# Two narrow diagonal blocks in one bank: 36 steps a round instead of 40, with another split of the value tiles and another order of the maximum units

**Trace summary.** How to read it: one execution, slowest core, us unless ns; L and a number is a source line. 1 busy time by engine, 2 the same in 40 slices (tenths; PEclk the granted TensorE clock), 3 DMA queues, 4 the chain that set the end, 5 groups by cost and what they waited for, 6 DMA issues and landing times.

```text
span 4725.3 us, 106866 instructions
## 1 busy us (share of the span) xinstructions
PE 4393.2 (93%) x41345; PEld 2614.2 (55%) x41345; DVE 2950.4 (62%) x3987; ACT 2828.1 (60%) x6419; POOL 815.2 (17%) x832
## 2 busy tenths in 40 slices
PE   4899999999999998999989999999999999999775
PEld 3455555555555555557845555555555555544664
DVE  3776876678666866672056678666876677775000
ACT  2467766676666755673246676666766677667211
POOL 3010001110111024400023320333023300110012
PEclk9799999999999999999989999999999999999888
DMA  5122224332332323324534332333233322220543
GB/s 169 40 73 65 36 59 95 74 70 46 95 78 70 63 82 105 105 53 149 189 85 117 91 74 54 89 111 78 46 96 90 103 52 49 60 60 29 170 155 120
DMA packets 238771, 406.97 MB, mean 86 GB/s; under 512 B 29324, under 2 KB 153484, under 8 KB 225164
## 3 DMA queue, kind: packets, MB, share of 16 engines
q1 hardware_dynamic: 235192, 391.76, 32.2%
q0 software_dynamic: 3072, 8.39, 0.6%
HBM read 264.25 MB, written 121.50 MB: 82 GB/s over the span
## 4 chain that ended last, share of the span: by engine, by line
PE 80%; DVE 8%; issue 4%; ACT 3%; DMA 3%; SPq 1%; POOL 1%; another core or an unknown queue 0%; ACTq 0%; DVEq 0%; POOLq 0%
PE ps_acc L828 24%; PE ps_r L779 22%; PE ps_p L802 11%; PE ps_r L865 5%; DVE part_max L1027 5%; PE ps_r L912 5%; PE ps_p L901 4%; ACT probs L673 3%; PE ps_r L869 2%; PE ps_r L873 2%; PE ps_r L785 2%; PE ps_p L808 2%; DVE xl L989 1%; DMA hid_f<-rows_by_expert 1%; PE ps_r L859 1%
## 5 line engine op out<-in xcount | busy, mean ns | idle before, releaser
L1027 DVE TENSOR_REDUCE part_max<-ps_p 128x2 f32<-128x1024 f32 (+3 forms) x2560 | 2615.5, 1060 | 1102.1 <-PE ps_p L802 861.4
L673 ACT ACTIVATE probs<-ps_r 128x512 f32<-128x512 f32 (+3 forms) x5120 | 2350.3, 537 | 716.0 <-PE ps_r L785 339.6
L779 PE MATMUL ps_r<-q_stack,k_stack 54*128 54x512 f32 (+3 forms) x5120 | 1687.5, 447 | 53.8 <-ACT probs L673 23.7
L828 PE MATMUL ps_acc<-probs,v_head 128*17 128x256 f32 x18432 | 1329.9, 378 | 0.0
L802 PE MATMUL ps_p<-k_stack,q_stack 52*128 52x512 f32 (+3 forms) x5120 | 1163.9, 414 | 129.7 <-DVE part_max L1027 106.6
L779 PEld LDWEIGHTS ps_r<-q_stack,k_stack 54*128 54x128 f32 x5120 | 733.6, 187 | 740.9 <-ACT probs L673 472.1
L802 PEld LDWEIGHTS ps_p<-k_stack,q_stack 52*128 52x128 f32 x5120 | 623.6, 191 | 246.6 <-DVE part_max L1027 203.3
L828 PEld LDWEIGHTS ps_acc<-probs,v_head 128*17 128x17 f32 x18432 | 466.7, 98 | 491.0 <-ACT probs L673 140.0
L785 PE MATMUL ps_r<-id,mk 64*128 64x64 bf16 x4096 | 362.6, 197 | 0.0
L808 PE MATMUL ps_p<-id,mk 64*128 64x64 bf16 x4096 | 353.3, 199 | 0.0
L1103 DVE COPY xf<-ps_r 128x256 f32<-128x256 f32 x60 | 25.5, 424 | 459.6 <-PE ps_r L912 459.6
(11 more groups left out here) (90 smaller groups left out, 2146.1 us busy)
## 6 DMA issues: line engine op xcount, KB each, us to landing
probs<-w_dram SPq DMA_DIRECT2D x60, 1024.0 KB, 8.3
q_stack<-parts SPq DMA_DIRECT2D x384, 128.0 KB
k_stack<-parts SPq DMA_DIRECT2D x384, 128.0 KB
parts<-pa SPq DMA_DIRECT2D x128, 256.0 KB, 2.7
parts<-pb SPq DMA_DIRECT2D x128, 256.0 KB, 4.2
o_sums<-acc_sb SPq DMA_DIRECT2D x1024, 17.0 KB
bk<-o_sums SPq DMA_DIRECT2D x64, 256.0 KB
bk<-recips SPq DMA_DIRECT2D x64, 256.0 KB
```

Of the source, the lines that this page charges most:

```text
L673: act.activation(probs[:, at % PBUF, u, 0:QW - q0], block_bank(g, n, u)[:, q0:QW], ACT.Exp)\
L779: mm[u] = pe.matmul(block_bank(g, n, u)[:, q0:QW], ks[s][r, kb * P:(kb + 1) * P], qs[s][r, qt * QW + q0:(qt + 1) * QW], start=True, stop=True)
L828: mm = pe.matmul(ps_acc[tile:tile + DH + 1, first:e % 2 * D + D], v_head[:, beta % 2, kb, 2 * p + u, :], probs[:, at % PBUF, u, lo - q0:to ...
L1027: dve.tensor_reduce(part_max[:, :, qb, kc], ps_p[:, p1_banks(g, n), 0:w], AX_X, ALU.max)\
```

**Starting point.**

| | before |
|---|---|
| median of 3 runs | 4728.19 us |
| profiled execution | 4727.35 us |
| its span | 4725.3 us |
| PE busy | 4393.2 us (93%), 41345 matmuls |
| PEld (weight loads) busy | 2614.2 us (55%) |
| DVE busy | 2950.4 us (62%) |
| ACT busy | 2828.1 us (60%) |
| POOL busy | 815.2 us (17%) |
| chain that ended last | PE 80%, DVE 8%, issue 4%, ACT 3%, DMA 3% |
| maxima (L1027, DVE) | x2560, 2615.5 us |
| exponentials (L673, ACT) | x5120, 2350.3 us |
| scores (L779, PE) | x5120, 1687.5 us |
| value matmuls (L828, PE) | x18432, 1329.9 us |
| units (L802, PE) | x5120, 1163.9 us |

**Computes.**

```python
# attention a (b: rotary q and k, no slopes, no biases), x: (4, 2048, 256)
q, k, v = heads(ln(x) @ Wq.T + bq), heads(ln(x) @ Wk.T + bk), heads(ln(x) @ Wv.T + bv)
scores = q @ k.T * 16 ** -0.5 - slope[h] * abs(i - j)       # j > i: -inf
x = x + (softmax(scores) @ v) @ Wo.T + bo
# feed-forward on the first 1024 rows: 8 experts, 2 of them a row
x = x + sum_over_2_experts(weight * (gelu(ln(x) @ w1[e]) @ w2[e])) + bias
```

**Patch.**

- Of each query tile's diagonal blocks, the one that is 384 wide and the one that is 128 wide share one PSUM bank and one step; one exponential reads both. The same holds for the maximum units, whose two maxima stay two instructions. A round has 36 steps (18 pairs).
- The value matmuls' column tiles are now (head, outer or inner 128-query blocks): outer is blocks 0 and 3, inner 1 and 2. They come in groups of two steps, or three at the end of a query tile; no group is due at pairs 14 and 32 of a round. The accumulator has one half in place of two in turn.
- The order in a pair is: both scores of n, units n and n + 1, both scores of n + 1.
- VectorE's layer norm comes in eight parts in place of six (statistics and scaling cut in two), at every second step; the second norm is spread over steps as well. Jobs have seven places a round instead of eight, and some loads come later.

```diff
-BLOCK = [(qt, kb, max(0, P * (kb - 4 * qt))) for qt in reversed(range(NQ)) for kb in range(4 * qt + 4)]
-assert STEPS == len(UNIT) == 40
+STEP = [slot for qt in reversed(range(NQ)) for slot in
+        [[(qt, kb, 0, 0)] for kb in range(4 * qt + 1)] +
+        [[(qt, 4 * qt + 1, P, 0), (qt, 4 * qt + 3, 3 * P, 3 * P)], [(qt, 4 * qt + 2, 2 * P, 0)]]]
+
+UNIT = [slot for qt in reversed(range(NQ)) for slot in
+        [[(qb, kc, QW, 0)] for qb in range(4 * qt, 4 * qt + 4) for kc in range(qt)] +
+        [[(4 * qt + 3, qt, QW, 0)], [(4 * qt + 2, qt, 3 * P, 0), (4 * qt, qt, P, 3 * P)], [(4 * qt + 1, qt, 2 * P, 0)]]]
+assert STEPS == len(UNIT) == 36
+def value_groups():
+
+    groups = []
+    for qt in reversed(range(NQ)):
+        at = [n for n, slot in enumerate(STEP) if slot[0][0] == qt]
+        while at:
+            n = 3 if len(at) == 3 else 2
+            groups.append(at[:n])
+            at = at[n:]
+    return groups
+GROUP_AT = {2 * (steps[-1] // 2 + 1): i for i, steps in enumerate(GROUP)}
...
+JOB_STEPS = (2, 10, 16, 20, 24, 28, 34)
...
-            out += [(loaded + 7 + i, ("ln", f, c, i)) for i in range(NEWTON + 3)]
+            out += [(loaded + 7 + 2 * i, ("ln", f, c, i)) for i in range(len(NORM_FROM))]
...
             def exp_block(g, n, u):
-                qt, kb, q0 = BLOCK[n]
-                at = STEPS * g + n
+                w, at = step_width(n), STEPS * g + n
                 if at >= PBUF:
-                    act.wait_ge(pv_mm, (at - PBUF) // 2 + 1)
+                    act.wait_ge(pv_mm, groups_to(at - PBUF))
                 act.wait_ge(s_mm[u], at + 1)
-                act.activation(probs[:, at % PBUF, u, 0:QW - q0], block_bank(g, n, u)[:, q0:QW], ACT.Exp)\
+                act.activation(probs[:, at % PBUF, u, 0:w], block_bank(g, n, u)[:, 0:w], ACT.Exp)\
                     .then_inc(ring_used, 1)
...
+                for at, (qt, kb, q0, col) in enumerate(STEP[n]):
                     for u in heads:
+                        if at == 0:
+                            pe.wait_ge(ring_used, PLACE[("s", g, n, u)] - RING + 1)
+                        r = slice(HALF * u, HALF * u + ROWS)
+                        mm[u] = pe.matmul(block_bank(g, n, u)[:, col:col + QW - q0], ks[s][r, kb * P:(kb + 1) * P],
+                                          qs[s][r, qt * QW + q0:(qt + 1) * QW], start=at == 0, stop=True,
+                                          skip_group_check=True)
...
             def times_v(g, grp):
-                pe.wait_ge(ring_used, PLACE[("s", g, 2 * grp + 1, 1)] + 1)
+                pe.wait_ge(ring_used, PLACE[("s", g, GROUP[grp][-1], 1)] + 1)
...
+                            for inner in range(2):
+                                chunks = [c for c in ((1, 2) if inner else (0, 3)) if c >= first]
+                                if not chunks:
+                                    continue
+                                to = [c - 1 if inner else c // 3 for c in chunks]
+                                tile = 32 * (2 * u + inner)
+                                src = buf[:, u, at + chunks[0]:at + chunks[-1] + 1:1 if inner else 3, :]
+                                mm = pe.matmul(ps_acc[tile:tile + DH + 1, to[0] * P:(to[-1] + 1) * P],
+                                               v_head[:, beta % 2, kb, 2 * p + u, :], src, start=kb == 0,
+                                               stop=n == GROUP[LAST_GROUP[qt]][-1], skip_group_check=True)
...
                     score(g, n, (0, 1))
                     if g + 1 < NG:
                         unit(g + 1, n)
-                    score(g, n + 1, (0,))
-                    if g + 1 < NG:
                         unit(g + 1, n + 1)
-                    score(g, n + 1, (1,))
-                    if n:
-                        times_v(g, n // 2 - 1)
-                    elif g % (NG // 2):
+                    score(g, n + 1, (0, 1))
+                    if n in GROUP_AT:
+                        times_v(g, GROUP_AT[n])
+                    elif n == 0 and g % (NG // 2):
                         times_v(g - 1, GROUPS - 1)
...
             def unit(g, n):
-                qb, kc, w = UNIT[n]
                 for u in range(2):
                     dve.wait_ge(p1_mm[u], STEPS * g + n + 1)
-                dve.tensor_reduce(part_max[:, :, qb, kc], ps_p[:, p1_banks(g, n), 0:w], AX_X, ALU.max)\
-                    .then_inc(p1_used, 1)
+                for qb, kc, w, col in UNIT[n]:
+                    mm = dve.tensor_reduce(part_max[:, :, qb, kc], ps_p[:, p1_banks(g, n), col:col + w], AX_X, ALU.max)
+                mm.then_inc(p1_used, 1)
```

More of the change, by code:

```diff
@@ L32 @@
 NEWTON = 3
+NORM_FROM = (0, 1, 2, 6, 9, 12, 15, 15)
 MASKED = -1e30
@@ L54 @@
 T_ROWS = 16 + 4 * H
-BLOCK = [(qt, kb, max(0, P * (kb - 4 * qt))) for qt in reversed(range(NQ)) for kb in range(4 * qt + 4)]
-UNIT = [(qb, kc, QW if kc < qt else P * (qb - 4 * qt + 1))
-        for qt in reversed(range(NQ)) for qb in range(4 * qt, 4 * qt + 4) for kc in range(qt + 1)]
-STEPS = len(BLOCK)
-assert STEPS == len(UNIT) == 40
[L62 to L66, removed]
+STEP = [slot for qt in reversed(range(NQ)) for slot in
[4 more added lines that the diff above has]
+        [[(4 * qt + 3, qt, QW, 0)], [(4 * qt + 2, qt, 3 * P, 0), (4 * qt, qt, P, 3 * P)], [(4 * qt + 1, qt, 2 * P, 0)]]]
+STEPS = len(STEP)
+assert STEPS == len(UNIT) == 36
+HI_UNITS = sum(1 for slot in UNIT if slot[0][0] >= TT // 2)
+FIRST_LO = next(n for n, slot in enumerate(STEP) if slot[0][0] == 1)
+def value_groups():
[7 more added lines that the diff above has]
+    return groups
+GROUP = value_groups()
+GROUPS = len(GROUP)
+GROUP_OF = {n: i for i, steps in enumerate(GROUP) for n in steps}
+GROUP_AT = {2 * (steps[-1] // 2 + 1): i for i, steps in enumerate(GROUP)}
+assert len(GROUP_AT) == GROUPS and GROUP_AT[STEPS] == GROUPS - 1
+LAST_GROUP = {qt: max(i for i, steps in enumerate(GROUP) if STEP[steps[0]][0][0] == qt) for qt in range(NQ)}
+EVAC_STEP = {qt: 2 * (GROUP[i][-1] // 2 + 1) + 1 for qt, i in LAST_GROUP.items() if qt}
 LATE_EVAC = 1
-C_HI, C_LO = 34, 6
-NO_JOB = (C_HI, C_LO)
+C_HI, C_LO = 30, 6
+JOB_STEPS = (2, 10, 16, 20, 24, 28, 34)
+assert all(n in GROUP_AT for n in JOB_STEPS + (C_HI, C_LO))
 def slots_from(t, n):
@@ L79, in slots_from @@
     while len(found) < n:
-        if t % 4 == 2 and t % STEPS not in NO_JOB:
+        if t % STEPS in JOB_STEPS:
             found += [t, t]
@@ L89, in batch_jobs @@
     r = beta - 1 if beta > 0 else None
-    out, loaded, xt_from = [], 0, 14
+    out, loaded, xt_from = [], 0, 22
     if r is not None:
@@ L115, in batch_jobs @@
             if routed(r, c - 1):
-                out += [(done, ("fn", r, c - 1, 0))]
+                out += [(done + i, ("fn", r, c - 1, i)) for i in range(len(NORM_FROM))]
             out += [(done + 1, ("bs", r, c - 1, 0))]
-        xt_from = at[-1] + 1 if norm else at[0] + 60
+        xt_from = at[-1] + 1 if norm else at[0] + 48
     return out
@@ L138, in jobs_of @@
     for t, job in sorted(batch_jobs(beta), key=lambda x: x[0]):
-        if min(t // STEPS, PAIRS - 1) == p:
+        assert t < STEPS * PAIRS or beta in (-1, NB)
+        if t // STEPS == p:
             steps[t % STEPS].append(job)
@@ L146, in jobs_of @@
         for k in range(stack_loads(g + 2)):
-            steps[min(3 + 3 * k, 24)].append(("sl", g + 2, k, 0))
+            steps[min(3 + 3 * k, 24) if (g + 2) % PAIRS else 10 + 3 * k].append(("sl", g + 2, k, 0))
     if g + 1 < NG:
@@ L361, in evac_index, with step_width, groups_to @@
             return NQ * g + NQ - 1 - qt
+        def step_width(n):
+            return sum(QW - q0 for _, _, q0, _ in STEP[n])
+        def groups_to(at):
+            g, n = divmod(at, STEPS)
+            return GROUPS * g + GROUP_OF[n] + 1
         def unit_index(f, c, u):
@@ L499, in store_o @@
                 for u in range(2):
[L500 to L503, removed]
+                    row = o_d[beta % 2, 2 * p + u, :, qt * QW:(qt + 1) * QW].rearrange("r (c n) -> r c n", n=P)
+                    for inner in range(2):
+                        to = row[:, 1:3, :] if inner else row[:, 0::3, :]
+                        tile = 32 * (2 * u + inner)
+                        src = acc_sb[tile:tile + DH + 1, e % 2, :].rearrange("p (c n) -> p c n", n=P)
+                        sp.dma_start(to, src).then_inc(o_st[e % 2], 16)
             def expert_weights(i, s):
@@ L570, in _ @@
                     for qt, at in EVAC_STEP.items():
-                        if n == at + 1:
+                        if n == at:
                             store_o(g, qt)
@@ L629, in job @@
                     pool.tensor_tensor(rows, rows, bias[:, :], ALU.add).then_inc(res_out, 1)
-                elif kind == "fn":
+                elif kind == "fn" and i == len(NORM_FROM) - 1:
                     nth = ly * (FT // CW) + c
@@ L680, in acc_evac @@
                     act.wait_ge(o_st[e % 2], 64 * (e // 2))
```

(72 more changed lines are left out.)

**Outcome.** The edit saved 5.8% of the run time.

| | before | after |
|---|---|---|
| median | 4728.64 us (4 runs, 4724.93 to 4737.85) | 4453.59 us (4 runs, 4447.95 to 4458.1) |
| ratio after to before | | 0.9415, 95% interval 0.9397 to 0.9433 |
| span of the profiled execution | 4725.3 us | 4445.9 us |
| mean granted TensorE clock | 0.958 | 0.965 |

The kernel is 275 us faster; 118 us were forecast, and the range ended at 4520 us. First the page of the kernel after: busy time by engine and the costliest groups (busy us, mean ns of one, idle time before them and what ended it).

What follows compares the result with a forecast made beforehand. TensorE's sequence was taken to set the pace outside the expert stages, with VectorE nearly as tight. Score and value savings less bank and empty-pair costs gave about 120 us gain: 4610 us, 4520 to 4700 in 8 cases of 10.

Steps and rivals of the forecast that it cites:

- TensorE's sequence sets the pace, and a pair has a fixed cost that narrow blocks hardly shrink.: Outside the expert stages TensorE is nearly always in use; a full pair takes 2.65 us, the narrowest 2.38 us.
- Half a score part a query tile, 178 to 212 us, less 50 us for the fuller bank, less 51 us for pairs without value matmuls: 18 pairs instead of 20 a round save 0.69 to 0.83 us for each of 256 query tiles, less two costs.
- the fuller bank: The merged bank brings one more score matmul and masks behind it, costing about 0.2 us a tile, 50 us.
- The first two terms: Half a score part saved per query tile, 178 to 212 us, against 50 us for the merged bank's extra matmul and masks.
- The third term: Two pairs a round without value matmuls can't beat VectorE's 2.36 us; 0.4 us taken, 51 us over 64 rounds.
- Outer and inner blocks shorten one block product to half width, 25 to 50 us.: In the value work, one of a tile's four block products halves in width, saving 0.1 to 0.2 us a tile.
- The new order costs nothing where VectorE keeps up.: Placing both maximum units between the two steps' scores in a pair was priced at no cost.
- The risk: Second unit ahead of both scores: VectorE delays starve ScalarE; 0.2 us in 1152 pairs, 230 us; slower by over 0.3%: 0.07.

**Why the prediction was wrong in size and right in direction.**

The main cause of the measured 275 us (4728.6 to 4453.6) is not one but three, each measured by a run that took it back. They overlap, so they don't simply add up. Undoing the merge of two narrow diagonal blocks, 40 steps a round instead of 36, gave 4599.1 us, so the merge is worth 146 us, with the job places that hang on it. Putting the value matmuls' column tiles back to left and right halves gave 4550.6 us, 97 us, part of which is only there with the merge. Putting VectorE's layer norm back from eight parts to six gave 4546.5 us, 93 us, and the eight parts alone in the kernel before (with the first transposes 8 steps later) gave 4636.4 us, 89 us under it. Two parts of the change lose time: the order of the maximum units (34 us) and the two places a round without value matmuls (72 us).

- **"TensorE's sequence sets the pace, and a pair has a fixed cost that narrow blocks hardly shrink."** Held for full and for narrow pairs. A full pair takes 2.65 us before and 2.66 us after, 1.66 or 1.67 us before its value matmuls and 0.99 us in them; the narrowest pair in 40 steps has 1.32 to 1.36 us ahead of them. In a round without projections the time fell from 51.9 to 48.7 us, and with 40 steps and the rest of the change it is 51.0 us: 2.3 of the 3.2 us came with the 36 steps. But TensorE's sequence set the pace less than the sum assumed, as the norm below shows.
- **"Half a score part a query tile, 178 to 212 us, less 50 us for the fuller bank, less 51 us for pairs without value matmuls": a net 94 us.** The part ahead of the value matmuls fell by 127 us in 63 rounds, with the norm's help; in the round without projections it fell by 1.1 us, 70 us over 64 rounds. The first two terms, 128 to 162 us, were about right: between the 40-step kernel and the 36-step kernel with value matmuls in every pair, this part fell from 2145.9 to 2004.7 us, by 141. The third term was too small: putting value matmuls back into both pairs gave 4381.8 us, 72 us less, where 51 were taken. Its working was off too. The prediction let such a pair last at least VectorE's 2.36 us; in a round without projections the two take 1.26 and 1.33 us, and the pairs behind them pay, with 2.28 and 2.76 us ahead of their value matmuls instead of 1.67 and 1.77. There TensorE waits 0.72 us for ScalarE and 0.25 us for VectorE; the prediction named VectorE alone.
- **"Outer and inner blocks shorten one block product to half width, 25 to 50 us." This step failed.** The value work fell by 144 us. The step looked at one block and not at the busiest of the four column tiles over the whole end of a query tile. Left and right halves in 40 steps give it 256 + 256 + 256 + 128 = 896 columns; outer and inner in the merged steps give it 256 + 256 + 128 = 640, since the 128-wide block fills the outer tile while the inner one streams 256. In the traces the value work of such an end takes 0.99 + 0.76 = 1.75 us before (two groups), 1.64 us in one group with left and right tiles, and 1.20 us after. That is 0.55 us a tile and 141 us over 256 tiles, and the 144 us are what it fell by in the traces over 63 rounds. Of this the tiles alone are 101 us (97 us between the medians). The other 43 us are not the tiles': one value group less at each such end, 1.75 to 1.64 us, makes up most of them, and the prediction gave a group no price of its own. The Trainium skill, page TensorEngine Tiling (Array Packing), section Key Properties, says that different tiles can execute in parallel and that changing the tiling mode drains TensorE. The trace agrees: 28 matmuls took 1.20 us where 24 took 1.64, and the weight loads stand idle for 0.24 us ahead of a value group and 0.42 us behind one that ends 256 wide (0.21 us behind one that ends 128 wide).
- **The norm was left out of the sum, though the change cut it finer. This step failed too: it was worth 89 to 93 us.** VectorE looked idle enough, 62% busy on average, and its layer norm is 216 of its 2950 us of work. But the unit matmuls share TensorE's queue with the scores, and VectorE's maxima free their banks. A part of four scalings held VectorE for 3.28 us and the next unit held TensorE for 2.68 us. With parts of two, at every second step, the longest such wait in the kernel before fell from 5.6 to 2.3 us, and all of them together by 61 us. The waits also cost clock: behind the 2.68 us TensorE's granted clock stood at 0.51 for 13 us, and sixteen value matmuls took 1.91 us instead of 1.06. In the first 63 rounds the lower of its two levels lasted 226 us before and 117 us with the finer norm alone, which is up to 54 us of the 89 by an estimate from the two levels. No run separates waits from clock. What of the gain is the cutting and what the wider spacing, or the spreading of the second norm, no run separates.
- **"The new order costs nothing where VectorE keeps up."** A full pair shows no cost, but the kernel as a whole pays: the old order of scores and maximum units alone gave 4419.1 us, 34 us less, and TensorE's waits for VectorE ahead of the units went from 185.0 to 89.2 us. The prediction had named as its risk that the second unit now stands ahead of both scores of its step. The risk was real, with 34 us in place of 230.

The written terms add up to 102 to 161 us, with 132 in the middle; the forecast took about 120. With the terms as measured the sum is 141 (score part) + 141 (value part) + 92 (norm) - 72 (pairs without value matmuls) - 34 (order) = 268 us of the 275. Some terms come from traces and some from runs, and they overlap, so that is agreement and not proof. The job places, the later stack loads, the accumulator's single half and the fuller bank's own cost were not tried alone: the merge, 146 us, the norm, 89 us, and the half of the tile gain that 40 steps can show, estimated at 57 us, come to 292 us, 17 us more than the whole; a cost of the new order would fill that gap, but it was tried in 36 steps only.

**What to carry to other kernels.**

When narrow blocks share steps, estimate the value work by the busiest column tile over the whole group of steps, and not by instruction. Keep heavy filler matmuls spread so that every pair has some: TensorE's own shortest schedule is no gain where it then waits for the engines behind it. An engine at 62% can still hold the critical one: look for its longest uninterrupted piece between two releases, and cut that before moving work off it. Count what a stall does to the granted clock behind it, and not only the stall.

**What the runs showed of the hardware that was not expected.**

Four scalings of 128x256 on VectorE took 1.37 us together with GpSimd idle (0.34 us each) and 3.28 us, in the other place 4.29 us, beside GpSimd's tensor_tensor instructions, which ran one after another and took 1.3 to 1.4 us each. The slower place, with TensorE's wait behind it:

```profile
3470.64 4.29 DVE L989 TENSOR_SCALAR xl<-xl,mv,r 128x256 f32<-128x256 f32 x4
3470.87 1.31 POOL L600 TENSOR_TENSOR swp<-swp,cs 128x512 f32<-128x512 f32 x1 [8.62 <-ACT probs L673]
...
3475.86 0.79 PE L802 MATMUL ps_p<-k_stack,q_stack 52*128 52x512 f32 x2 [3.69 <-DVE part_max L1027]
```

So beside GpSimd the scaling takes up to 2.92 us longer, and TensorE pays for it with a wait of 3.69 us. The finer norm does not remove this: all scalings of the first norms together take 54.0 us in the kernel before and 64.7 us in the one after. It makes the piece between two maxima shorter. The maxima, which read PSUM, are not stretched: two of them took 2.36 us from 1212.76 on in the kernel before, 1.18 us each as elsewhere, and beside them ran

```profile
1212.79 2.52 POOL L615 TENSOR_TENSOR bk<-bk 128x512 f32<-128x512 f32 x2 [10.80 <-DMA bk<-x_in_dram]
```

The Trainium skill, page SBUF — State Buffer, section SBUF: two separate sides, has a shared port pair of VectorE and GpSimd that is "an exclusive lock, not a bandwidth split", taken by GpSimd and by some forms of VectorE's instructions; the stretched scalings beside unstretched maxima agree with it, and no run here took GpSimd's work away to show it alone.
